# Neighbour counts of a graph layer: one-hots over joint source/destination keys in strips of 64 destinations, counts written already transposed

### Which function is being tuned?

```python
msg = local_feats[src]
agg = jax.ops.segment_sum(msg, dst, num_segments=n)
deg = jax.ops.segment_sum(jnp.ones((src.shape[0],), local_feats.dtype), dst, num_segments=n)
h_neigh = agg / jnp.maximum(deg, 1.0)[:, None]
rst = local_feats @ W_self.T + h_neigh @ W_neigh.T + b
return jax.nn.relu(rst)
```

### What was edited?

The node number of a source is split as src = 128 * (src >> 7) + (src & 127). The edge's key is 1280 * (src >> 7) + dst. A strip is 64 destinations, so that a one-hot over (source tile, destination in the strip) has 10 x 64 = 640 entries: `hot_key` compares 640 int16 keys with the edge's key, less the strip's first destination. The other one-hot, `hot_lo`, has 128 entries for src & 127; one instruction with broadcast operands makes it for five visits. The product of the two gives the counts with sources on the partitions, which is the form that `agg` takes; the transposes, `counts`' second pass and `adj_l` go. The degrees come from products of the counts with two columns of ones (`ones_r`). Every strip is visited in trips of ten chunks (`HB` was 3), and the strips' first chunks and trips are loaded to registers once, ahead of the loop. TensorE's order becomes self(t), hist(t), agg(t-1), and the scaling of `acc` goes from VectorE to ScalarE. `adj_f` is the float32 form of the counts, used only where a tile needs more than four trips.

```diff
-HB = 3
+HB = 10
+WD = 64
+SW = T * WD
+STRIPS = NP // WD
+HOT_PIECES = [[(0, 512), (512, SW)], [(0, 384), (384, SW)]]
 CE = 125
 CH = E // CE
-FEW = 4096 // CE
+FEW = 4096 // (CE * HB)
...
+        def by_strip(adj):
+            return adj[:, :, :].rearrange("p j (h w) -> p h j w", h=2)
+
+        def strips_of(o_):
+            return o_[:, 0:NP].rearrange("p (h j w) -> p h j w", h=2, j=T)
+
+        def span_values(eng):
+            words = [eng.value_load(span_i[0:1, i:i + 1], min_val=0, max_val=(1 << 24) - 1) for i in range(12)]
+            return ([(words[g // 3] >> (8 * (g % 3))) & 255 for g in range(STRIPS)],
+                    [(words[7 + g // 4] >> (6 * (g % 4))) & 63 for g in range(STRIPS)])
+
+        def visits_of(eng):
+            words = [eng.value_load(span_i[0:1, 7 + i:8 + i], min_val=0, max_val=(1 << 24) - 1) for i in range(5)]
+            return [(words[g // 4] >> (6 * (g % 4))) & 63 for g in range(STRIPS)]
...
+                if t == 7:
+                    pe.wait_ge(s_bounds, 1)
+                    o_ = begin("spans")
+                    pe.matmul(o_[0:1, 0:21], span[:, 0:1], ident[0:STRIPS, 0:21], start=True, stop=True)
+                    end(pe.matmul(o_[0:1, 21:41], span[:, 3:4], ident[0:STRIPS, 0:20], start=True, stop=True), "spans")
...
             pe.wait_ge(s_span, 1)
+            trips = visits_of(pe)
             ticket = pe.alloc_register("pe_steps")
             pe.reg_mov(ticket, 0)
+
+            def self_product(t):
+                wh, wl = weights(W_SELF)
+                end(rows_product(begin(("self", t))[0:rows(t), :], act_h, act_l, cols(t), wh, wl), ("self", t))
+
+            def histogram(t):
+                o_ = begin(("hist", t))
+                if t >= 2:
+                    pe.wait_ge(s_deg, t - 1)
+                for c0 in (0, 512, 1024):
+                    pe.matmul(o_[:, c0:c0 + 2], zero16[:, 0:P], zero16[:, 0:2], start=True, stop=True)
+                for half in range(2):
+                    with pe.Fori(0, pe.snap(trips[2 * t + half]).with_bounds(min_val=0, max_val=CH // HB), 1):
+                        for b in range(HB):
+                            pe.reg_add(ticket, ticket, 1)
+                            pe.wait_ge(s_hot, pe.snap(ticket))
+                            for c0, c1 in HOT_PIECES[half]:
+                                last = pe.matmul(o_[:, half * SW + c0:half * SW + c1], hot_lo[0:CE, b, :], hot_key[0:CE, b, c0:c1],
+                                                 start=False, stop=True, skip_group_check=True)
+                            last.then_inc(s_hotfree, 1)
+                end(pe.matmul(o_[:, NP - 2:NP], zero16[:, 0:P], zero16[:, 0:2], start=False, stop=True,
+                              skip_group_check=True), ("hist", t))
+
+            def aggregate(v):
+                r = rows(v)
+                o_ = begin(("agg", v))[0:r, :]
+                deg = slot[jobs[("hist", v)][0]][0:r, NP + P:NP + P + 2]
+                wait_drained(pe, ("hist", v))
+                if v == 0:
+                    for tt in (T - 2, T - 1):
+                        wait_drained(pe, ("y", tt))
+                for j in range(T):
+                    a = adj_h[0:rows(j), j, 0:r]
+                    pe.matmul(o_, a, y_h[0:rows(j), j, :], start=j == 0, stop=False, skip_group_check=True)
+                    pe.matmul(deg, a, ones_r[0:rows(j), :], start=j == 0, stop=False, skip_group_check=True)
+                for j in range(T):
+                    pe.matmul(o_, adj_h[0:rows(j), j, 0:r], y_l[0:rows(j), j, :], start=False, stop=False,
+                              skip_group_check=True)
+                many = pe.snap(trips[2 * v] + trips[2 * v + 1])
+                with pe.If(many > FEW + 1):
+                    for j in range(T):
+                        a = adj_f[0:rows(j), j, 0:r]
+                        pe.matmul(o_, a, y_h[0:rows(j), j, :].bitcast(F32), start=j == 0, stop=False, skip_group_check=True)
+                        pe.matmul(o_, a, y_l[0:rows(j), j, :].bitcast(F32), start=False, stop=False, skip_group_check=True)
+                        pe.matmul(deg, a, ones[0:rows(j), 0:2], start=j == 0, stop=False, skip_group_check=True)
+                pe.matmul(deg, zero16[:, 0:r], zero16[:, 0:2], start=False, stop=True, skip_group_check=True) \
+                  .then_inc(s_degf, 1)
+                end(pe.matmul(o_[:, 0:2], zero16[:, 0:r], zero16[:, 0:2], start=False, stop=True,
+                              skip_group_check=True), ("agg", v))
+
             for t in range(T + 1):
                 if t < T:
-                    o_ = begin(("hist", t))
-                    for c0, c1 in COUNT_PIECES:
-                        pe.matmul(o_[:, c1 - 2:c1], zero16[:, 0:P], zero16[:, 0:2], start=True, stop=True)
-                    c_first = pe.value_load(span_i[t:t + 1, 0:1], min_val=0, max_val=CH - 1)
-                    c_end = pe.value_load(span_i[t:t + 1, 1:2], min_val=1, max_val=CH)
-                    with pe.Fori(c_first, c_end, HB):
-                        pe.reg_add(ticket, ticket, 1)
-                        for b in range(HB):
-                            pe.wait_ge(s_hot[b], pe.snap(ticket))
-                            for c0, c1 in COUNT_PIECES:
-                                last = pe.matmul(o_[:, c0:c1], hot_dst[0:CE, b, :], hot_src[0:CE, b, c0:c1],
-                                                 start=False, stop=True, skip_group_check=True)
-                            last.then_inc(s_hotfree[b], 1)
-                    end(pe.matmul(o_[:, NP:NP + 2], zero16[:, 0:P], zero16[:, 0:2], start=False, stop=True,
-                                  skip_group_check=True), ("hist", t))
+                    self_product(t)
+                    histogram(t)
...
+                    aggregate(t - 1)
...
+            def degrees(t):
+                r = rows(t)
+                act.wait_ge(s_degf, t + 1)
+                act.activation(deg_s[0:r, t:t + 1], slot[jobs[("hist", t)][0]][0:r, NP + P:NP + P + 1], ACT.Copy) \
+                   .then_inc(s_deg, 1)
+
+            act.wait_ge(s_gain_u, 1)
             for t in range(T):
+                r = rows(t)
+                act.activation(acc[0:r, t, :], acc[0:r, t, :], ACT.Identity, bias=shift_u[0:r, t:t + 1],
+                               scale=gain_u[0:r, t:t + 1]).then_inc(s_gained, 1)
+                if t:
+                    degrees(t - 1)
+                    wait_filled(act, ("agg", t - 1))
                 o_ = wait_filled(act, ("hist", t))
-                if t:
-                    act.wait_ge(s_deg, t)
-                    wait_filled(act, ("AT", t - 1))
-                act.activation(counts[:, :], o_[:, 0:NP + 2], ACT.Copy).then_inc(drained["W0"], 1)
-                if t:
-                    wait_filled(act, ("agg", t - 1))
-                hi(("AT", t), adj_h[:, :], lambda o_: o_[:, 0:NP])
+                act.activation(by_strip(adj_h), strips_of(o_), ACT.Copy).then_inc(s_adj, 1)
+                act.activation(by_strip(adj_f), strips_of(o_), ACT.Copy).then_inc(s_adj, 1)
+                act.wait_ge(s_adj, 2 * t + 2)
+                act.sem_inc(drained[jobs[("hist", t)][0]], 1)
+            degrees(T - 1)
             act.wait_ge(s_rowc, 96)
...
-            dve.tensor_copy(edge_f[:, :, :], edge_i[:, :, :]).then_inc(s_ef, 1)
+            step(dve.tensor_scalar(edge_p[:, 0:2, :], edge_i[:, 0:2, :], 7, None, ALU.logical_shift_right))
+            step(dve.tensor_scalar(edge_p[:, 2:4, :], edge_i[:, 0:2, :], P - 1, None, ALU.bitwise_and))
+            step(dve.tensor_copy(edge_d[:, :, :], edge_i[:, 2:4, :]))
+            step(dve.tensor_copy(edge_f[:, 2:4, :], edge_p[:, 0:2, :]))
+            step(dve.scalar_tensor_tensor(edge_f[:, 2:4, :], edge_f[:, 2:4, :], float(NP), edge_d[:, :, :],
+                                          ALU.mult, ALU.add))
+            dve.tensor_copy(edge_f[:, 0:2, :], edge_p[:, 2:4, :]).then_inc(s_ef, 1)
             dve.wait_ge(s_ef, 1)
...
+                    step(dve.tensor_tensor(span[:, 2:3], span[:, 1:2], span[:, 0:1], ALU.subtract))
+                    step(dve.tensor_scalar(cover[:, 0:CH // HB], chunk_no[:, 0:CH // HB], float(HB), span[:, 2:3], ALU.mult, ALU.is_lt))
+                    dve.tensor_reduce(span[:, 3:4], cover[:, 0:CH // HB], AX.X, ALU.add).then_inc(s_bounds, 1)
+                    dve.wait_ge(s_bounds, 1)
+                if t == 7:
+                    o_ = wait_filled(dve, "spans")
+                    dve.tensor_tensor(spans[:, :], o_[0:1, 0:41], places[:, :], ALU.mult).then_inc(drained["W0"], 1)
+                    wait_drained(dve, "spans")
+                    step(dve.tensor_reduce(span_words[:, 0:7], spans[:, 0:21].rearrange("p (a b) -> p a b", b=3), AX.X, ALU.add))
+                    step(dve.tensor_reduce(span_words[:, 7:12], spans[:, 21:41].rearrange("p (a b) -> p a b", b=4), AX.X, ALU.add))
+                    dve.tensor_copy(span_i[:, :], span_words[:, :]).then_inc(s_span, 1)
...
```

(136 more changed lines are left out.)

29 lines of the change are left out of this document (5 added, 24 removed).

### Where does the old version spend its time?

How to read it: one execution, slowest core, us unless ns; L and a number is a source line. 1 busy time by engine, 2 the same in 40 slices (tenths; PEclk the granted TensorE clock), 3 DMA queues, 4 the chain that set the end, 5 groups by cost and what they waited for, 6 DMA issues and landing times.

```text
span 1062.3 us, 14830 instructions
## 1 busy us (share of the span) xinstructions
PE 934.7 (88%) x5037; PEld 738.9 (70%) x5037; DVE 729.5 (69%) x1298; ACT 400.7 (38%) x726; POOL 364.7 (34%) x411
## 2 busy tenths in 40 slices
PE   2979999999999999799788899897898989976993
PEld 1735565566888887688667888786887868774771
DVE  7466887876126658722566897988988956762687
ACT  2201011011121220411556776776777646114550
POOL 4420000000310015043103884668557576105562
PEclk9989999999899999899999998999999999956996
DMA  7210000000110002449910033030330050614450
GB/s 242 80 39 1 1 1 0 1 1 1 40 40 1 1 1 80 147 131 304 296 26 3 8 81 80 15 81 9 80 86 9 7 184 13 264 69 128 136 154 17
DMA packets 24419, 75.80 MB, mean 71 GB/s; under 512 B 5326, under 2 KB 5494, under 8 KB 22053
## 3 DMA queue, kind: packets, MB, share of 16 engines
q1 hardware_dynamic: 19076, 61.10, 17.9%
q0 software_dynamic: 4080, 11.48, 3.6%
q10 hardware_dynamic: 1200, 2.40, 1.0%
HBM read 51.75 MB, written 22.62 MB: 70 GB/s over the span
## 4 chain that ended last, share of the span: by engine, by line
PE 70%; DVE 17%; ACT 5%; issue 3%; POOL 3%; DMA 1%; DVEq 0%; POOLq 0%; SPq 0%; ACTq 0%
PE psum L824 11%; PE psum L894 10%; PE psum L835 8%; PE psum L953 6%; PE psum L910 4%; PE psum L1001 4%; PE psum L1022 3%; PE psum L1044 3%; PE psum L1023 3%; PE psum L1002 3%; DVE pr_l L1809 3%; PE psum L1040 3%; DVE piece_neg L1748 3%; PE psum L1169 2%; PE psum L1182 2%
## 5 line engine op out<-in xcount | busy, mean ns | idle before, releaser
L686 POOL CAST pr_h<-pr 128x626 fp32r<-128x626 f32 (+3 forms) x160 | 147.4, 929 | 154.1 <-ACT pr L1337 151.4
L1748 DVE TENSOR_REDUCE piece_neg<-psum 128x1 f32<-128x626 f32 (+3 forms) x160 | 127.7, 805 | 45.4 <-PE psum L1002 44.5
L1809 DVE TENSOR_TENSOR pr_l<-pr,pr_h 128x626 fp32r<-128x626 f32 (+3 forms) x160 | 148.4, 932 | 13.4 <-POOL pr_h L686 13.0
L1337 ACT ACTIVATE pr<-psum 128x626 f32<-128x626 f32 (+3 forms) x160 | 111.0, 694 | 98.3 <-PE psum L1023 97.1
L1581 DVE TENSOR_SCALAR hot_src<-iota,edge_t 125x1280 bf16<-125x1280 f16 x177 | 100.8, 570 | 36.4 <-PE psum L894 19.1
L1240 ACT ACTIVATE psum<-psum,piece_neg 128x626 f32<-128x626 f32 (+3 forms) x160 | 120.3, 752 | 9.1 <-DVE piece_neg L1748 8.1
L894 PE MATMUL psum<-hot_src,hot_dst 125*128 125x512 bf16 x531 | 112.2, 354 | 8.6 <-DVE hot_dst L1583 8.6
L704 POOL CAST w_h<-stage 128x2048 fp32r<-128x2048 f32 x8 | 15.5, 1934 | 280.4 <-PE psum L824 227.1
L894 PEld LDWEIGHTS psum<-hot_src,hot_dst 125*128 125x128 bf16 x531 | 40.7, 99 | 76.6 <-DVE hot_dst L1583 50.5
L1044 PE MATMUL psum<-pr_l,val 128*64 128x314 f32 (+3 forms) x320 | 74.5, 314 | 15.1 <-DVE pr_l L1809 14.5
L1040 PE MATMUL psum<-pr_h,val 128*128 128x314 f32 (+3 forms) x320 | 74.5, 314 | 3.7 <-ACT sums L1224 3.7
(11 more groups left out here) (357 smaller groups left out, 2227.7 us busy)
## 6 DMA issues: line engine op xcount, KB each, us to landing
stage<-in_w_all SPq DMA_DIRECT2D x10, 1024.0 KB, 4.8
qk_dram<-big SPq DMA_DIRECT2D x32, 320.0 KB, 4.5
experts<-in_w_experts SPq DMA_DIRECT2D x8, 1024.0 KB, 9.3
big<-qk_dram SPq DMA_DIRECT2D x20, 320.0 KB, 8.1
stack_x<-qk_dram SPq DMA_DIRECT2D x12, 320.0 KB, 7.4
big<-qk_dram SPq DMA_DIRECT2D x5, 640.0 KB, 4.8
acc<-in_x SPq DMA_DIRECT2D x9, 256.0 KB, 4.6
x_dram<-acc SPq DMA_DIRECT2D x9, 256.0 KB
```

The source lines that it names most:

```text
L686: pool.tensor_copy(pr_h[0:r, i % DEEP, 0:w], pr[0:r, i % DEEP, 0:w]).then_inc(s_phi, 1)
L1337: act.activation(pr[0:r, i % DEEP, 0:w], o_[0:r, at0:at1], ACT.Exp).then_inc(drained["S"], 1)
L1748: dve.tensor_reduce(piece_neg[0:rows(a), h % 2, a, c:c + 1], o_[0:rows(a), at0:at1], AX.X, ALU.max, negate=True) \
L1809: dve.tensor_tensor(pr_l[0:r, i % DEEP, 0:w], pr[0:r, i % DEEP, 0:w], pr_h[0:r, i % DEEP, 0:w].bitcast(F32), ALU.subtract).then_inc(s_plo, 1)
```

### How fast was the old version?

| | before |
|---|---|
| median of three runs (lowest to highest) | 1061.61 us (1061.26 to 1063.68) |
| the profiled execution: its time, its span | 1064.31 us, 1062.3 us |
| busy over the span: TensorE, VectorE, ScalarE | 88%, 69%, 38% |
| loop over destinations: from the last product with W_neigh to the first product of the next stage | 59.1 to 267.4 us |
| TensorE busy, VectorE busy, granted clock from 142 to 162 us | 20.00 us, 16.15 us, 1.00 |
| TensorE busy, granted clock from 60 to 82 us | 13.96 us of 22, 0.84 |
| VectorE between its last low part of y and its first comparison (two register loads and the entry of its loop) | 60.06 to 62.07 us |
| VectorE from the cast of the edges to the last `diag` | 23.12 to 25.23 us |

### Faster or slower?

The edit saved 3.1% of the run time.

| | before | after |
|---|---|---|
| median (lowest to highest), us | 1061.73 (1061.26 to 1063.68) | 1028.46 (1026.7 to 1031.54) |
| ratio of the medians, 95% interval | | 0.9686 [0.9662, 0.9709] |
| profiled span, us | 1062.3 | 1025.9 |
| last product with W_neigh ended / first histogram ended / first product of the next stage, us | 59.1 / 79.1 / 267.4 | 63.0 / 81.4 / 233.0 |
| one tile in the steady loop, us | 19.62 | 15.46 |

The kernel is 33.3 us faster by the medians. Of the two profiled executions, the spans differ by 36.4 us and the ends of the loop by 34.4 us, so that all but about 2 us of the gain lies before the loop's end. The loop itself, from the last product with W_neigh to the first product of the next stage, went from 208.3 to 170.0 us, and it began 3.9 us later.

The account below looks back on a forecast made before the run. VectorE was taken to pace the histogram, TensorE the tile. Ten tiles at 4.8 us saved give 48 us, against about 2, 3 (mostly covered) and 2.7 us, with about 2 back: 1018 us, some 44 gained, range 1008 to 1036.

Parts of the forecast that it names:

- Inside the histogram VectorE sets the pace, and TensorE sets the tile's.: Tile loop before the change: weight loads wait 0.29 us a visit for VectorE's comparisons, every 0.63 us; TensorE has no slack.
- 640 int16 keys compare in about 0.30 us, if int16 runs at the f16 rate.: VectorE's key comparison in the histogram: 640 keys in about 0.30 us, from 16-bit growth of 0.31 us between 128 and 1280.
- the rival, keys at the float32 rate and 1092 us: VectorE's key comparison takes 0.75 us, a visit 0.90, a tile some 22.5; kernel near 1092 us; chance of slower 0.10.
- The broadcast comparison of five visits, 0.75 us.: VectorE's low one-hots in the histogram: 640 elements at 1.16 ns each, 0.75 us for five visits, 0.15 us each.
- The removed transposes and the new degree products cancel.: TensorE in each tile: transposes save 1.09 us; ten degree products with their weight loads cost about 1.1 us.
- A histogram of 6.2 us and a tile of 14.8.: Each tile: ten visits prepared during agg and self, others partly at VectorE's pace; histogram 6.2 us, tile 14.8, 4.8 saved.
- About 2.7 us at the end, where agg(9), the last tile's products with y, waits for two copies of the counts.: Loop's end: agg(9) follows agg(8) and waits for two copies of the counts, a cost of about 2.7 us.
- About 2 us given back at the end by the removed transposes.: Loop's end: without the last transposes, about 2 us comes back against the added costs.
- About 2 us of edge preparation ahead of y.: Ahead of y, before the loop: edge preparation adds about 2 us.
- About 3 us of register loads and start, mostly covered.: Loop's start: register loads and start cost about 3 us, mostly covered by self(0), the first tile's self product.

### Why was the prediction right in direction and 10 us too hopeful?

The main cause. The gain of 33.3 us (1061.73 to 1028.46 us, interval of the ratio 0.9662 to 0.9709) lies in the histogram of each tile, which fell from 10.96 to 6.6 us, and it takes two things together. Strips of 64 destinations in place of 128 halve the products, so that TensorE needs 0.28 us a visit; and ten pairs of one-hot buffers let VectorE prepare half of a tile's 20 visits while TensorE does the other products. Each was taken away on the chip. With one wait and one comparison a visit the kernel took 1019.2 us; with its buffers also cut to five, and the order of the products changed so that five can be kept filled, 1053.2 us: VectorE waits with a full ring, and the histogram runs at VectorE's 0.46 us a visit, 8.3 us. With five buffers and strips of 128 it took 1076.8 us, slower than before: TensorE alone needs 11.1 us for the 20 visits, and the histogram is as long as it was. No run has ten buffers of that width. The narrow one-hot is also half as large, and ten of them lie where five wide ones would. By the traces the ten histograms together take 43 us less; the later start of the loop (3.9 us) and the slow end of it (5.5 us) are the main losses against that.

Point by point:

- *Inside the histogram VectorE sets the pace, and TensorE sets the tile's.* Right. Before, each visit's weight load waited 0.29 us for VectorE inside the histogram.
- *640 int16 keys compare in about 0.30 us, if int16 runs at the f16 rate.* Right: 0.30 us, and with strips of 128 the 1280 int16 keys took 0.46 us, where 1280 f16 numbers took 0.47 us before. So the rival, keys at the float32 rate and 1092 us, did not come. The Trainium skill, "VectorE: DVE Perf Modes", section "What auto-detection actually checks", has the fastest mode of a one-source instruction hang on 16-bit tensors of step 1 and on a source and a destination in SBUF whose outer dimensions are both even or equal. The trace agrees: the keys and their one-hots meet both, and 640 keys more took 0.16 us.
- *The broadcast comparison of five visits, 0.75 us.* Right, 0.74 us. The same sum says that it is worth nothing, 0.15 us a visit as the single comparisons had, and with single comparisons the kernel took 1031.7 us against 1028.5, a difference that the intervals don't resolve.
- *The removed transposes and the new degree products cancel.* Right: 1.09 us a tile went and about 1.0 us came.
- *A histogram of 6.2 us and a tile of 14.8.* This is the first term that was mis-sized: 6.6 and 15.46 us, 0.66 us a tile, about 6 us over nine steady tiles. Two parts make it up. The second ten visits wait for five buffers to come free and start 1.7 us into the histogram and not earlier, and agg, a tile's products of the counts with y, takes 5.9 us with its degree products where about 5.7 had been counted. With a wait for one buffer (and single comparisons) the histogram fell to 5.7 us, a tile to 14.6 and the kernel to 1019.2 us; about 3 us of this last gain is not the wait's but the clock's, which did not fall at the end of the loop in that kernel's trace.
- *About 2.7 us at the end, where agg(9), the last tile's products with y, waits for two copies of the counts.* The wait is there, 2.64 us. What was missed is that TensorE's clock falls behind it: at a granted clock of 0.50 agg(9) took 8.8 us, 3 us more. With a product of the next stage moved into the gap the kernel took 1021.1 us, 7.4 us less, at a clock of 1.00. The wait (2.6 us) and the clock (8.8 less 5.9, 2.9 us) together account for 5.5 us of that; the rest is within the spread of the runs.
- *About 2 us given back at the end by the removed transposes.* Not found there: before, TensorE did the last self product while the transposed counts were written, and waited only 0.35 us. Gone instead are two waits of TensorE around the first tile's transposes, 1.36 and 1.53 us; how much of them the transposes caused, the trace doesn't show. So the size of this term came out by luck.
- *About 2 us of edge preparation ahead of y.* It cost 3.9 us: the products with W_neigh ended at 63.0 us and not at 59.1. The preparation itself took VectorE 1.6 us longer (23.46 to 27.17 us against 23.12 to 25.23). Behind it, after a wait of 2.56 us, the transposes of x ran at about half their rate (20 in 4.43 us; ten took 1.29 us before), though the trace has the granted clock at 1.00 there. No run takes this apart.
- *About 3 us of register loads and start, mostly covered.* The twelve loads hold VectorE for 7.6 us, more than the first tile's self product covers. But before the change two loads and a first comparison of 4.18 us stood there. The stretch from the last product with W_neigh to the end of the first histogram was 20.0 us before and 18.4 after; less a steady histogram (10.96 and 6.6 us) and, after, the self product (2.8 us), both leave 9.0 us. So no loss is left here.

The three missed sizes, 6 + 3 + 1.9 us, make up about the 10.5 us between 1018 and 1028.5 us.

### What carries over to other kernels?

When one engine feeds another through a ring, work out the stage as two limits: the consumer's own pace over all pieces, and the producer's pace over the pieces that are not yet in the ring when the stage begins. Halving the size of a piece helped here because it lowered the first limit and let the ring hold twice as many, which lowered the second. The narrow pieces with five places in the ring gained 8.9 us (1053.2 against 1062.0 us); a ring of ten wide pieces was not run. Free ring places one at a time (10 places and a wait for one gave 1019 us, a wait for five 1032 us, of which the tiles carry about 10), and fill a gap in front of a run of products with independent ones, since the gap may also cost the clock (2.9 us here).

### What did the runs show of the hardware?

- After a gap of 2.64 us TensorE ran at a granted clock of 0.50 for about 7 us of work (224.3 to 231.2 us) in the changed kernel. It fell to 0.50 behind a gap of 2.6 us in the kernel with single comparisons too, and in the three with five pairs of buffers. In the kernel that waits for one buffer the gap is the same (215.0 to 217.6 us) and the clock stayed at 1.00. So the fall does not follow from the gap alone; what else decides it is open.
- Fewer and larger comparisons saved nothing that the times resolve (1028.5 and 1031.7 us). A comparison of 128 elements has a row of 0.25 us, but its neighbours on VectorE start 0.16 us behind it. The two-source comparison of 640 elements has 0.82 us and a step of 0.74. By a formula for the float32 addition of two tensors in the Trainium skill, "VectorE: DVE Perf Modes", section "The TRN2 errata — SBUF-src ops pay a fixed extra latency per instruction", an instruction takes (N + 151) / 0.96 ns, which gives an estimate of 0.824 us for 640; the trace agrees, with a mean of 0.821 us, though one operand here is f16.
- A register load on VectorE took about 0.6 us (twelve from 63.86 to 71.4 us), and TensorE's clock was at 0.50 when the first histogram began behind them.
